# Expert outputs kept in slot order, with gather, gating and layer norm moved into the next attention

## The diff under test

The SwiGLU loop no longer scatters. SyncE stores each slot's 128 result rows as they stand, by a plain DMA, and the tables that only the scatter needed are gone. The slot of each pair and the pair's weight stay in SBUF. The read back, the gating and the layer norm over all tiles are gone as stages: the attention gathers the two result rows of each token by indirect DMAs (16 of them for a batch), weighs and adds them to the residual, normalizes, and turns the tile for the projections. For batch 0 this comes ahead of the attention, with DVE weighing and adding. For batches 1 to 3 POOL gathers, weighs and adds while the attention of the batch before runs; DVE takes the statistics in score steps 9 to 17, ACT takes the root in step 18, normalizes in steps 19, 23, 27 and 31, and PE turns the tiles beside the outputs of query tiles 3 to 6. The loop over batches is written out. The split input of the attention has room for two batches. Score products of fewer than 256 columns are no longer widened to 256.

```diff
# swiglu_experts
-                for i in range(SLOTS + LAG):
-                    if i < SLOTS:
...
-                    if i >= LAG:
-                        pool.wait_ge(y_taken, i - LAG + 1)
-                        g.indirect_dma_start(y_rows, bass.IndirectOffsetOnAxis(scatter_to[:, i - LAG:i - LAG + 1], 0),
-                                             y_out[(i - LAG) % 4][:], None).then_inc(scattered[(i - LAG) % 4], 16)
...
+                for i in range(SLOTS):
+                    if i >= 4:
+                        pool.wait_ge(x_turned, i - 3)
+                    g.indirect_dma_start(x_in[i % 4][:], None, x_rows,
+                                         bass.IndirectOffsetOnAxis(gather_from[:, i:i + 1], 0)).then_inc(gathered[i % 4], 16)
...
             @block.sync
             def _(sp):
+                for i in range(SLOTS):
+                    sp.wait_ge(y_taken, i + 1)
+                    sp.dma_start(y_rows[i * P:i * P + P], y_out[i % 4][:]).then_inc(stored[i % 4], 16)
                 for i in range(4):
-                    sp.wait_ge(scattered[i], 16 * (SLOTS // 4))
-                pairs = y_rows[0:PAIRS].rearrange("(q t p) c -> p q t c", q=2, p=P)
...
+                    sp.wait_ge(stored[i], 16 * (SLOTS // 4))
# attention3
+        RING = 6
+        COUNT_AT, ROOT_AT, INVERT_AT, NORM_AT = 9, 18, 18, 19
+        def gather(g, b, n):
+            m, choice = divmod(n, 2)
+            at, pair_group = b * 2 * M + n, choice * TILES + m * B + b
+            g.indirect_dma_start(y_in[at % RING][:], None, k.y_rows,
+                                 bass.IndirectOffsetOnAxis(k.pair_slot[:, pair_group:pair_group + 1], 0)).then_inc(
+                                     gathered[at % RING], 16)
...
             def _(pool):
...
+                for n in range(RING, 2 * M):
+                    pool.wait_ge(pair_added, n - RING + 1)
+                    gather(g, 0, n)
+                for b in range(1, B):
+                    for n in range(2 * M + AHEAD + 1):
+                        if n < 2 * M:
+                            pool.wait_ge(pair_added, b * 2 * M + n - RING + 1)
+                            gather(g, b, n)
+                        if 0 <= n - AHEAD < 2 * M:
+                            weigh_pair(b, n - AHEAD)     # tensor_scalar, y_in by its weight
+                        if n > AHEAD:
+                            add_pair(b, n - AHEAD - 1)   # tensor_tensor, resid plus y_in
+                    if b == 1:
+                        weights.split_loaded(pool, g)
...
-                            some = slice(lo, max(min(keys, lo + 512), lo + 256))
+                            some = slice(lo, min(keys, lo + 512))
...
             def _(dve):
+                for n in range(2 * M):
+                    m, choice = divmod(n, 2)
+                    loaded(dve, n)
+                    if choice:
+                        dve.wait_ge(pair_added, n)
+                    v.scalar_tensor_tensor(k.resid[:, m, 0], y_in[n % RING][:], weight[:, m * B, choice:choice + 1],
+                                           k.resid[:, m, 0], ALU.mult, ALU.add).then_inc(pair_added, 1)
...
-                with dve.Fori(0, B) as b:
+                for b in range(B):
...
+                            if joins(b, qi):
+                                low(b + 1, qi - FIRST_QI)
+                        if b + 1 < B:
+                            if 0 <= n - COUNT_AT < M:
+                                count(b + 1, n - COUNT_AT)
...
             def _(act):
+                def normalize(b, j):
+                    act.wait_ge(inverted, 2 * b + 2)
+                    for m in (2 * j, 2 * j + 1):
+                        if j >= 2:
+                            act.wait_ge(x_turned, b * TWOS + j - 1)
+                        s.activation(normal[m % 4][:], k.resid[:, m, b], ACT.Identity, bias=shift[:, m:m + 1],
+                                     scale=scale[:, m:m + 1]).then_inc(normed, 1)
...
+                            if n == ROOT_AT:
+                                root_of(b + 1)           # ACT.Sqrt between the steps' ACT.Exp
+                            if n >= NORM_AT and (n - NORM_AT) % 4 == 0 and (n - NORM_AT) // 4 < TWOS:
+                                normalize(b + 1, (n - NORM_AT) // 4)
# build
-                layer_norm(k, "ln3a_", xh, xT, True)
-                attention3(k, xT)
+            attention3(k, k.pair_weight)
```

More of the change, by code:

```diff
@@ L335, in attention0, with sem @@
         neg_max, total, inv = sb("b_neg_max", [P, 2]), sb("b_total", [P, M]), sb("b_inv", [P, M])
-        sem = k.sem
+        def sem(name):
+            k.conv_sems.append(ctx.enter_context(nc.semaphore(name)))
+            return k.conv_sems[-1]
         turned, relued, y_done = sem("b_conv_turned"), sem("b_relued"), sem("b_y_done")
@@ L1081, in swiglu_experts @@
             before8 = sbo("before8", [P, E, E])
-            steps, numbers, slot_no = sbo("steps", [P, MOST]), sbo("numbers", [P, P]), sbo("slot_no", [P, SLOTS])
+            steps, numbers = sbo("steps", [P, MOST]), sbo("numbers", [P, P])
             first_slot = sbo("first_slot", [P, SLOTS])
@@ L1142, in _ @@
                     r.tensor(pe)
-                    pe.wait_ge(consts, 10)
+                    pe.wait_ge(consts, 9)
                     pe.wait_ge(masked, 2)
@@ L1244, in swiglu_experts @@
         y_out = [sb(f"y_out{i}", [P, C]) for i in range(4)]
[L1245 to L1253, removed]
+        gathered, stored = ([sem(f"{n}{i}") for i in range(4)] for n in ("gathered", "stored"))
         x_turned, hi_taken, lo_taken = sem("x_turned"), sem("hi_taken"), sem("lo_taken")
         h1_ready, h3_ready, gate_ready, multiplied = sem("h1_ready"), sem("h3_ready"), sem("gate_ready"), sem("multiplied")
-        h_turned, h_taken, y_ready, y_taken, added = sem("h_turned"), sem("h_taken"), sem("y_ready"), sem("y_taken"), sem("added")
+        h_turned, h_taken, y_ready, y_taken = sem("h_turned"), sem("h_taken"), sem("y_ready"), sem("y_taken")
         H_1, H_3 = ([ps[:, b + i, 0:H2] for i in range(2)] for b in (0, 2))
         X_T, H_T, Y = ps[:, 4, 0:P], ps[:, 5], [ps[:, 6 + i, 0:C] for i in range(2)]
-        tiles = k.resid[:].rearrange("p m b c -> p (m b) c")
-        LAST, LAG = SLOTS - TURN, 6
+        LAST = SLOTS - TURN
         with nc.Block() as block:
@@ L1398, in _ @@
                 take_h(SLOTS - 1)
[L1400 to L1404, removed]
             @block.vector
@@ L1711, in _, with attention3 @@
                 add(BLOCKS - 1)
-def attention3(k, xT):
+def attention3(k, weight):
     nc, ps = k.nc, k.psum
@@ L1725, in attention3 @@
         sb = lambda *x: k.sb(*x, ctx=ctx)
+        xT = Split(k, "f_xT", [P, 2 * N], ctx)
         qk = [[sb(f"f_{n}{h}", [P, N], F32R) for h in range(HEADS)] for n in "qk"]
@@ L1732, in attention3 @@
         inv, inv_wide, invT = sb("f_inv", [P, 2, HEADS]), sb("f_inv_wide", [P, 2, HEADS, HD]), sb("f_invT", [P, P])
+        RING = 6
+        y_in = [sb(f"f_y_in{i}", [P, C]) for i in range(RING)]
+        parts, mv = sb("f_parts", [P, M, 6]), sb("f_mv", [P, M, 2])
+        root, scale, shift = sb("f_root", [P, M]), sb("f_scale", [P, M]), sb("f_shift", [P, M])
+        normal = [sb(f"f_normal{i}", [P, C]) for i in range(4)]
         weights = Splitting(k, "f_weights", k.split_last, [k.y[:, i * E * H3:(i + 1) * E * H3] for i in range(2)])
@@ L1737, in attention3 @@
                  "t_ready4", "t_ready5", "t_taken4", "t_taken5", "o_ready", "wide_ready", "i_ready", "i_taken", "y_taken",
-                 "z_ready", "added")
+                 "z_ready", "added", "pair_weighed", "pair_added", "counted", "agreed", "rooted", "inverted", "normed",
+                 "x_turned", "x_high", "x_low")
         (consts, proj_ready, hi_taken, proj_taken, v_ready, v_taken, s_ready, max_ready, prob_ready, t_ready4, t_ready5, t_taken4, t_taken5,
-         o_ready, wide_ready, i_ready, i_taken, y_taken, z_ready, added) = (k.sem("f_" + n) for n in names)
+         o_ready, wide_ready, i_ready, i_taken, y_taken, z_ready, added, pair_weighed, pair_added, counted, agreed, rooted,
+         inverted, normed, x_turned, x_high, x_low) = (k.sem("f_" + n) for n in names)
+        gathered = [k.sem(f"f_gathered{i}") for i in range(RING)]
         OUT, INV = [ps[:, 6 + i, 0:P] for i in range(2)], [ps[:, 6 + i, P:2 * P] for i in range(2)]
@@ L1789, in attention3, with turned_x, joins, x_place @@
         cols = lambda half: slice(half * 512, half * 512 + 512)
+        TWOS = M // 2
+        FIRST_QI = 3
+        COUNT_AT, ROOT_AT, INVERT_AT, NORM_AT = 9, 18, 18, 19
+        def turned_x(b, j):
+            return ps[:, j if b == 0 else 6 + (FIRST_QI + j) % 2, 256:512]
+        def joins(b, qi):
+            return b + 1 < B and FIRST_QI <= qi < FIRST_QI + TWOS
+        def x_place(part, b, j):
+            tokens = part[:, b % 2 * N:b % 2 * N + N].rearrange("c (h w) -> c w h", w=W)
+            return tokens[:, 8 * j:8 * j + 8]
+        def gather(g, b, n):
```

(129 more changed lines are left out.)

23 lines of the change are left out of this document (10 added, 13 removed).

## What the kernel has to compute

```python
t = t + _L2_ffn_ref(_ln_t(t), ...)        # SwiGLU, 8 experts, top 2
t = t + _L3_attn_ref(_ln_t(t), ...)       # causal attention, 4 heads of 32
t = t + _L3_ffn_ref(_ln_t(t), ...)        # GELU, 8 experts, top 2

def _L2_ffn_ref(x, router_w, w1, w2, w3):
    probs = jax.nn.softmax(flat @ router_w.T, axis=-1)
    topk_probs, topk_idx = jax.lax.top_k(probs, 2)
    topk_probs = topk_probs / (jnp.sum(topk_probs, axis=-1, keepdims=True) + 1e-09)
    ...
    h = jax.nn.silu(h1) * h3              # 341 hidden values per expert
    y = jnp.einsum('neh,ech->nec', h, w2)
    return jnp.einsum('ne,nec->nc', gates, y)

def _L3_attn_ref(x, W_attn, W_proj):
    q, k, v = jnp.split(x @ W_attn, 3, axis=2)
    att = softmax(where(causal, q k^T / sqrt(32), min))
    return (att v) @ W_proj

def _ln_t(v, eps=1e-05):
    return (v - mean(v)) / jnp.sqrt(var(v) + eps)
```

## Baseline

| | |
|---|---|
| median of 3 runs | 1177.92 us (1175.81 to 1178.75) |
| the profiled execution's own time | 1178.65 us |
| its span | 1176.9 us |
| busy: PE, DVE, ACT, POOL | 972.2, 776.0, 636.7, 262.1 us |
| PE share of the span | 83% |
| granted PE clock, mean | 0.899 |

### One profiled run, no edit

The page is one execution under the profiler, slowest core; times in us unless marked ns, Lnnn a source line. Parts: engine busy times, 40 slices in busy tenths (PEclk is TensorE's granted clock), DMA queues, the critical chain, the costliest instruction groups (busy, mean ns, idle before and its releaser), DMA issues. The chain is left out here.

```text
span 1176.9 us, 23782 instructions
## 1 busy us (share of the span) xinstructions
PE 972.2 (83%) x7915; PEld 780.2 (66%) x7916; DVE 776.0 (66%) x1951; ACT 636.7 (54%) x1446; POOL 262.1 (22%) x288
## 2 busy tenths in 40 slices
PE   4988999957275779999970799998989677999998
PEld 4968888846163677888860567666676455777785
DVE  6035567686837854444437787887878764888997
ACT  0025444434416034444434876877868565888886
POOL 1038200032200557777753310000000000000000
PEclk9989999979576569999995699999999877999999
DMA  7024200000002001111125200000000006466430
GB/s 278 4 65 143 73 0 0 1 0 1 0 1 72 1 26 53 51 51 51 51 44 140 75 1 2 0 0 0 0 0 0 1 1 136 93 109 112 101 80 19
DMA packets 32711, 54.02 MB, mean 46 GB/s; under 512 B 4194, under 2 KB 17906, under 8 KB 32008
## 3 DMA queue, kind: packets, MB, share of 16 engines
q1 hardware_dynamic: 28040, 43.75, 14.5%
q0 software_dynamic: 4608, 9.45, 2.9%
HBM read 44.14 MB, written 9.04 MB: 45 GB/s over the span
## 5 line engine op out<-in xcount | busy, mean ns | idle before, releaser
L1915 DVE TENSOR_REDUCE f_neg_max<-psum 128x1 f32<-128x128 f32 (+7 forms) x128 | 95.5, 751 | 17.0 <-PE psum L1843 15.7
L1617 ACT ACTIVATE e_hid<-psum,f_b 128x512 f32<-128x512 f32 x128 | 87.7, 690 | 30.4 <-PE psum L88 28.6
L906 PE MATMUL psum<-ident,y 128*128 128x128 f32 x128 | 33.3, 410 | 84.9 <-ACT y L866 84.2
L1971 ACT ACTIVATE f_prob<-psum,f_neg_max 128x128 f32<-128x128 f32 (+7 forms) x128 | 95.2, 745 | 13.2 <-DVE f_neg_max L1915 11.7
L1857 PE MATMUL psum<-ident,f_prob 128*128 128x128 f32 x576 | 91.0, 286 | 11.9 <-ACT f_prob L1971 10.1
L1685 DVE TENSOR_TENSOR e_weighted<-e_hid,e_gate_all 128x512 f32<-128x512 f32 x128 | 87.5, 684 | 11.9 <-DMA e_gate_all<-gate_rows 11.9
L1417 DVE TENSOR_TENSOR e_hid<-e_gate,psum 128x342 f32<-128x342 f32 x72 | 36.8, 511 | 80.2 <-ACT e_gate L1371 78.6
L906 PEld LDWEIGHTS psum<-ident,y 128*128 128x128 f32 x128 | 21.8, 206 | 96.4 <-ACT y L866 95.8
L1376 ACT COPY e_hidT<-psum 128x128 f32<-128x128 f32 (+1 forms) x216 | 42.7, 270 | 66.9 <-PE psum L1319 66.8
L1278 POOL DMA_INDIRECT y_rows<-e_y_out,e_scatter_to x72 | 71.1, 987 | 28.5 <-issue 19.8
L1274 POOL DMA_INDIRECT e_x_in<-x_rows,e_gather_from x72 | 69.9, 970 | 26.7 <-issue 21.6
(11 more groups left out here) (378 smaller groups left out, 2674.4 us busy)
## 6 DMA issues: line engine op xcount, KB each, us to landing
e_gate_all<-gate_rows SPq DMA_DIRECT2D x16, 1024.0 KB, 11.5
conv_taps<-in_taps SPq DMA_DIRECT2D x8, 448.0 KB, 9.4
b_stage<-in_w SPq DMA_DIRECT2D x4, 684.0 KB, 4.0
conv_x<-in_x_conv SPq DMA_DIRECT2D x2, 1024.0 KB, 6.0
resid<-in_x_tok SPq DMA_DIRECT2D x1, 2048.0 KB, 14.3
x_rows<-y SPq DMA_DIRECT2D x1, 2048.0 KB, 8.7
e_xT_hi<-y_rows SPq DMA_DIRECT2D x4, 512.0 KB, 6.9
e_xT_lo<-y_rows SPq DMA_DIRECT2D x4, 512.0 KB, 7.4
```

Of the source, the lines that this page charges most:

```text
L906: mm = t.transpose(ps[:, m, b * P:b * P + P], xh[:, m * B + b], k.ident[:])
L1617: s.activation(hid[n % HID][:], ps[:, n % 4], ACT.Gelu, bias=k.f1_b[:, n:n + 1]).then_inc(hid_taken, 1)
L1915: v.tensor_reduce(neg_max[:, n:n + 1], sc(n), AX.X, ALU.max, negate=True).then_inc(max_ready, 1)
L1971: s.activation(prob[n % 4][:, 0:(n // HEADS + 1) * P], sc(n), ACT.Exp, bias=neg_max[:, n:n + 1], accum_out=total[:, n:n + 1]).then_inc(pro ...
```

## Measured

Run time went down by 2.2%.

The changed kernel takes 1151.26 us (median of 4 runs, 1150.07 to 1152.53), against 1176.87 us for the kernel before in the same comparison. The ratio is 0.978 with a 95% interval of 0.9766 to 0.9794, so it is 2.2% or 25.6 us faster. The profiled span is 1150.2 us.

What follows compares the result with a forecast made beforehand. POOL's gather and scatter, 2.58 us a slot, were taken to pace the SwiGLU slots, with PE next at about 2.07 us. Slots -32, head -14 and joined work +13 gave -33 us, 1145 us, range 1129 to 1161 us.

Steps and rivals of the forecast that it cites:

- The slots: SwiGLU slots: without the scatter POOL needs 1.28 us, PE paces at about 2.07 us; 0.5 us less each, about 32 us.
- The head for batch 0: Ahead of the attention: gating and layer norm of 49.5 us become about 35 us for batch 0 alone, gaining 14 us.
- The joined work: Score steps of three batches carrying the next one's layer norm: half shows, 4 to 5 us a batch, 13 us in all.
- Two table loads: Score steps, on ACT for the root: two loads of 1.28 us in each batch's joined work, half of which shows.
- The strongest way to end slower: Score steps: late POOL rows stall DVE at step 9, three 12 us stalls, no slot gain, 1220 us; slower's chance 0.03.

## Looking back

### Why the time fell by 25.6 us and not by 33 us

**The main cause.** The gain is that of the SwiGLU slots. With only the scatter replaced by a plain store, and the old read back, gating, layer norm and attention kept, the kernel took 1150.39 us against 1177.54 us before; the full change took 1151.26 us. (That kernel reads the results back in the old order, so each token gets other rows, of the same size.) A slot cost POOL a gather and a scatter, 0.97 and 0.99 us with 0.30 us of issue before each, 2.57 us in all, and but for the first and the last slots POOL went from one to the next without waiting for another engine. Without the scatter it needs 1.25 us, stands 1.2 us before each gather until PE releases it, and a slot takes 2.11 us. From the first to the last of the 72 result copies that is 179.2 against 149.6 us.

**Everything else nearly cancelled.** Moving gather, gating and layer norm into the attention took 17.3 us from the path ahead of it (50.2 us became 32.9 us) and gave 22.0 us back inside it (265.2 us became 287.2 us).

**Step by step.**

- *The slots, forecast -32 us by POOL's pace: right.* Measured -29.6 us. The forecast used the 2.07 us of the first, written-out slots; the hardware loop of 8 slots runs at 2.13 us on average, as one slot in eight takes 2.5 us.
- *The head for batch 0, forecast about 35 us in place of 49.5 us, a gain of 14 us: right.* Measured 32.9 us, a gain of 17.3 us. The first gather went out 3.0 us after the last result copy, where 4 us were forecast for the last store and the entry. The 16 gathers took 20.4 us (20.5 us forecast), 1.25 us apart but for one gap of 1.99 us. The last rows were added 1.5 us after that and not 2.5 us, as the 2.5 us until rows land count from the start of their DMA. The statistics and the root took 1.8 us more, and normalizing and turning 6.2 us.
- *The joined work, forecast 4 to 5 us for each of three batches, 13 us in all: too small, and this is the term that was mis-sized.* It measured 10.3, 6.1 and 5.8 us, and 22.0 us in sum with batch 3's -0.3 us. The forecast added up the busy time of the joined work and let half of it show. The busy time was about right: in batch 1 DVE rose from 53.1 to 57.6 us and ACT from 49.0 to 54.6 us. What it left out is the lower clock behind a stop of PE, 1.4 us in batch 1 (6.1 us less these are 4.7 us, which was the forecast), and in batch 0 the POOL operations that hold DVE, some 3.5 us; both are told below. With the statistics, root, normalizing and turning left out, and POOL's gathers and sums kept, batches 1 and 2 took 66.0 and 65.9 us, as in the kernel before (65.8 and 65.9 us), so the joined norm is the cause and POOL's data work is not.
- *Two table loads, priced at 2 x 1.28 us and half hidden: right for the wait, but the wait cost as much again in clock.* The root needs another table than the exponentials around it. At step 18 DVE waited 2.01 us for it, DVE's wait then held PE for 1.90 us, and the granted clock fell from 1.00 to 0.50, from 2.4 to 1.2 GHz, so that five transposes took 1.30 us where they had taken 0.74. With a function in place of the root that needs no table load PE stopped there for 0.53 us, the clock stayed at 1.00, and batches 1 and 2 fell by 2.8 and 2.9 us. In batch 1 these 2.8 us are 1.4 us of PE's stop and 1.4 us over the next two score steps, most of which ran at half clock. The whole kernel took 1147.97 us against 1151.26 us. Batch 0 fell by 0.8 us only, since DVE was held there by POOL in any case. The Trainium skill, on the page "ScalarE activation tables: per-element evaluation and per-set limits", section "What a function is on this engine", says that two functions in different sets are one load of 1283 ns apart; the trace agrees with 1.28 us.
- *The other 3 us of batches 1 and 2* (69.0 against 65.8 us with the loads gone) go with the rest of the joined norm. Which of its parts costs how much was not taken apart.
- *Batch 0's own extra of some 4 us was not in the forecast.* In the kernel before POOL split the last weights during the projections; now it splits them during the score steps, at 645 to 658 us. Two short DVE operations took 1.82 and 2.85 us there in place of 0.23 and 0.17 us, and each ended within 0.1 us of the end of a POOL subtraction of 4.5 us. PE stopped there for 1.73 and 3.48 us, the second time behind the table loads too, and the granted clock was 0.50 from about 653 to 663 us. With the subtractions cut to 256 columns the second took 0.44 us and batch 0 fell from 77.7 to 74.2 us. The Trainium skill, page "SBUF — State Buffer", section "Who interferes with whom", states that a DVE instruction with two SBUF inputs contends with a GpSimd instruction that reads SBUF, and that the port pair they share is an exclusive lock; by that rule the operation of 2.85 us, which has two SBUF inputs, waits for the end of the subtraction, and the trace agrees.
- *The strongest way to end slower, rows that come too late and hold DVE at step 9: did not occur.* POOL's last sum for batch 1 ended at 644.1 us, and the last statistics of it were taken at 648.5 us.
- *Score products of under 256 columns no longer widened, and the loop written out: no effect that can be seen.* Batch 3, which has both and no joined work, took 65.9 us against 66.2 us.

Between the two profiles the gain is 26.7 us in place of 33 us: 9 us too little for the joined work and 2.4 us too much for the slots, against 3.3 us more from the head and 1.8 us outside all three. So the median of 1151.26 us owes its nearness to 1145 us in part to errors that met each other; that it is faster at all rests on the slots, and their mechanism was right.

### What to carry to other kernels

Read the pace of a loop from the engine that never waits, not from the busiest one. PE was busy 170.8 of 180 us in the slots, yet POOL's two indirect DMAs of 0.97 and 0.99 us and their 0.30 us of issue set the pace, and a plain store from another queue gave all of the gain. The busy share misled, for the same 1,120 matmuls at the same granted clock of 1.00 are shown with 147.3 us once POOL no longer held them up:

```profile
434.00:614.00 180.00, 170.76 (x1121) 144.16 (x1119) 73.37 (x209) 86.38 (x349) 133.26 (x137) 1.00 0.18 50
...
433.50:583.50 150.00, 147.31 (x1120) 142.42 (x1118) 68.43 (x209) 85.64 (x349) 59.92 (x64) 1.00 0.24 60
```

(The window of the slots in the kernel before, then in the changed kernel: length; busy us of PE, of its weight loads, DVE, ACT, POOL; clock; DMA share; GB/s.)

Work that is moved into the idle time of a chained loop is to be priced by what it makes the chain wait for, not by its busy time against the engine's idle share; a function with its own table in the middle of such a loop cost 2.8 us a batch, half of it PE's stop and half the lower clock behind it.

Before a large rearrangement is kept, time its parts alone: here one of them gave 27.2 us, and the others together added nothing to it (1151.26 against 1150.39 us).

### What the runs showed of the hardware

- A stop of PE of 1.90 us, in a stretch at full clock, was followed by a granted clock of 0.50 from about 731.6 to 735 us; a stop of 0.53 us at the same place, with the table loads gone, left the clock at 1.00. With the weight split in pieces the stop behind the same table loads was 2.25 us long and was followed by 0.50 from about 729.5 to 736 us, and that batch was 1.7 us longer. One and the same pair of loads can so cost different amounts.
- DVE's operations that read PSUM, and statistics with one SBUF input (0.27 us at 648.5 us, in the middle of a POOL subtraction), ran at their usual length beside POOL's two subtractions. Only a broadcasting copy from SBUF to SBUF (1.82 us in place of 0.23 us) and an operation with two SBUF inputs (2.85 us in place of 0.17 us) were held. With the subtractions in pieces that copy was held beside POOL's cast of 2048 columns too: 1.27 us from 647.05 us, until 0.1 us after the cast ended.
- POOL issues an indirect gather of 128 rows every 1.25 us (0.94 us and 0.30 us before it), and the rows land 2.5 us (median) after the issue.
